# Six decoder layers on one chip: reordered first two stages, residual sums on TensorE, norms in halves, new front of the experts

### What is the reference?

```python
x = _layernorm(x + _L0_attn_ref(x, ...))            # 16 heads of 128, causal
x = _layernorm(x + _L0_xattn_ref(x, ctx_2048, ...)) # 16 q heads, 4 kv heads, 64 keys, rmsnorm of q and k
x = _layernorm(x + _L0_ffn_ref(x, ...))             # recurrent/standard fused attention, 16 heads of 16
x = _layernorm(x + _L1_attn_ref(x, ...))            # differential attention over the 32 head maps of a token
x = _layernorm(x + _L1_xattn_ref(x, ctx_2048, ...)) # 16 heads of 128, 64 keys
x = _layernorm(x + _L1_ffn_ref(x, ...))             # 32 experts of 96, top 8 of each token
...
router_logits = x @ gate_w.T                        # in _L1_ffn_ref
masked_w, _count = _masked_routing(router_logits)   # softmax over the top 8
g = jnp.einsum('th,eih->tei', x, w_gate_proj)
u = jnp.einsum('th,eih->tei', x, w_up_proj)
h = jax.nn.silu(g) * u * masked_w[:, :, None]
out = jnp.einsum('tei,ehi->th', h, w_down_proj)
```

### What was edited?

Stage one: the last context projection and the last heads' products change places, and the preparation of the context keys is in two parts. Stage two: the units go by tile first and by four heads second, the sum and norm of a tile are issued tile by tile, the last unit has a score bank of its own, and one group of folded values moves from ahead of the first query projection into the pipeline. Stages three, four and five: `x` is added by a product with the identity into the bank of the output projection, the subtraction and scaling go by halves of the columns, each half turned in a bank of its own and copied alone. Stage five's norm leaves out the scaling; the experts' first product takes the unscaled `x` as soon as its split halves are there, the router comes behind it, and the factor is applied in the logits, the SiLU and the experts' weights. Some folded products and roundings of expert weights are in other places.

The diff, cut to its core:

```diff
+
+    def summed_base(self):
+        return self.previous.summed_end() if self.previous else 0
+
+    def summed_end(self):
+        return self.summed_base() + (0 if self.added_by_product else len(self.tiles))
+
+    def add_by_product(self, pe):
+        st, t = self.st, self.tiles[0]
+        pe.matmul(self.part(t), st.ident[:], st.x[:, t, :], start=True, stop=False)
+
     def vector_sum(self, dve, i):
         st, n, t = self.st, self.base + i, self.tiles[i]
+        total = self.part(t) if self.added_by_product else st.x[:, t, :]
 
         dve.wait_ge(self.out_ready, n + 1 if self.summed_apart else self.end)
-        if self.scaled_before:
+        if self.added_by_product:
+            pass
+        elif self.scaled_before:
             dve.scalar_tensor_tensor(st.x[:, t, :], st.x[:, t, :], st.rstd[:, t:t + 1], self.part(t), ALU.mult,
                                      ALU.add).then_inc(self.summed, 1)
         else:
             dve.tensor_tensor(st.x[:, t, :], self.part(t), st.x[:, t, :], ALU.add).then_inc(self.summed, 1)
-        dve.wait_ge(self.summed, n + 1)
-        dve.bn_stats(st.stats[:, t, :], st.x[:, t, :]).then_inc(self.stats_done, 1)
+        if not self.added_by_product:
+            dve.wait_ge(self.summed, self.summed_base() + i + 1)
+        dve.bn_stats(st.stats[:, t, :], total).then_inc(self.stats_done, 1)
         dve.wait_ge(self.stats_done, n + 1)
         dve.bn_aggr(st.moments[:, t, :], st.stats[:, t, :]).then_inc(self.aggregated, 1)
         dve.wait_ge(self.aggregated, n + 1)
         if self.scale_later:
-            dve.tensor_scalar(st.x[:, t, :], st.x[:, t, :], st.moments[:, t, 0:1], None,
-                              ALU.subtract).then_inc(self.x_ready, 1)
+            for part in [tile_cols(c) for c in range(DC)] if self.halves else [slice(0, DM)]:
+                dve.tensor_scalar(st.x[:, t, part], total[:, part], st.moments[:, t, 0:1], None,
+                                  ALU.subtract).then_inc(self.x_ready, 1)
             if i < len(self.tiles) - 1:
                 return
             for j in self.tiles:
     def vector_apply(self, dve, i):
         st, n, t = self.st, self.base + i, self.tiles[i]
         dve.wait_ge(self.rstd_done, n + 1)
-        dve.tensor_scalar(st.x[:, t, :], st.x[:, t, :], st.moments[:, t, 0:1], st.rstd[:, t:t + 1],
-                          ALU.subtract, ALU.mult).then_inc(self.x_ready, 1)
+        total = self.part(t) if self.added_by_product else st.x[:, t, :]
+        for part in [tile_cols(c) for c in range(DC)] if self.halves else [slice(0, DM)]:
+            dve.tensor_scalar(st.x[:, t, part], total[:, part], st.moments[:, t, 0:1], st.rstd[:, t:t + 1],
+                              ALU.subtract, ALU.mult).then_inc(self.x_ready, 1)
 
     def vector(self, dve):
...
 
     def tensor_turn(self, pe, i):
         st, t = self.st, self.tiles[i]
-        pe.wait_ge(self.x_ready, self.base + i + 1)
+        if self.halves:
+            for c in range(DC):
+                pe.wait_ge(self.x_ready, self.ready_base() + c + 1)
+                pe.transpose(self.turns[c][:, 0:P], st.x[:, t, tile_cols(c)], st.ident[:]).then_inc(self.turned, 1)
+            return
+        pe.wait_ge(self.x_ready, self.ready_base() + i + 1)
         for c in range(DC):
             last = pe.transpose(self.turns[i][:, tile_cols(c)], st.x[:, t, tile_cols(c)], st.ident[:])
         last.then_inc(self.turned, 1)
...
             scores(h)
             if 2 <= h < HEADS - 1:
                 project(h + 1)
-            if h == HEADS - 1:
-                st.project_context(pe)
             if h % QUAD < TILES:
                 values(h // QUAD, h % QUAD)
+            if h == HEADS - 1:
+                turn_probs(h - 1)
+                weigh(h - 2)
+                project_out(h - 3)
+                st.project_context(pe)
+                continue
             if h >= 3:
                 project_out(h - 3)
                 weigh(h - 2)
                 pe.wait_ge(st.xs_lo, 1)
                 project(2)
                 weigh(0)
-        st.turn_context_values(pe)
         turn_probs(HEADS - 1)
         weigh(HEADS - 2)
         project_out(HEADS - 3)
+        st.turn_context_values(pe)
         weigh(HEADS - 1)
         project_out(HEADS - 2)
         project_out(HEADS - 1)
...
                 normalise(h)
+                if h == 0:
+                    splits.vector_halves(dve, prepared, 1)
             if h in (5, 6):
                 t = h - 5
                 dve.wait_ge(st.x_loaded, 32)
                 dve.tensor_tensor(st.x[:, t, :], st.x[:, t, :], bo[:, :], ALU.add)
-            if 1 <= h < HEADS - 3:
+            if 1 <= h < HEADS - 1:
                 splits.vector(dve, h + 1)
-            elif h > HEADS - 3 and h < HEADS + 1:
-                splits.vector(dve, h)
             if 1 < h < HEADS and h % QUAD == 1:
                 keep_v(h // QUAD)
             if h == HEADS:
                 st.prepare_context_keys(dve)
-                st.bias_context_keys(dve)
             if h >= 2:
                 keep_z(h - 2)
+            if h == HEADS - 1:
+                splits.vector(dve, h + 1)
+            if h == HEADS:
+                st.bias_context_keys(dve)
         st.average_context_keys(dve)
         n.vector(dve)
...
 
     def tensor(pe):
         def project(i):
-            g, t = divmod(i, TILES)
+            t, g = divmod(i, QUADS)
             if t == 0:
                 pe.wait_ge(*splits.arrival("ca_wq", g))
             w = splits.parts("ca_wq", g, DC, BANK)
             if i >= 2:
                 pe.wait_ge(q_ready, i - 1)
             for c, k, m, first, end in passes():
-                last = pe.matmul(qbank[t][:, :], xs[:, k, c, tile_cols(t)], w[:, m, c, :], start=first, stop=end)
+                last = pe.matmul(qbank[i % 2][:, :], xs[:, k, c, tile_cols(t)], w[:, m, c, :], start=first, stop=end)
             last.then_inc(q_projected, 1)
 
         def turn_q(i):
...
-            if i < UNITS:
-                turn_q(i)
-            if i + 2 < UNITS:
-                project(i + 2)
-            if i < UNITS:
-                scores(i)
+        project(1)
+        pe.wait_ge(vw_ready, 3)
+        pe.wait_ge(st.xs_lo, 3)
+        for i in range(UNITS - 2):
+            turn_q(i)
+            project(i + 2)
+            scores(i)
+            if i == 1:
+                fold_values(pe, 3)
             if i == 2:
-                pe.wait_ge(before.summed, before.end)
-            if 2 <= i < UNITS:
+                pe.wait_ge(before.summed, before.summed_end())
+            if i == 4:
+                pe.wait_ge(vw_ready, QUADS)
+            if i >= 2:
                 project_out(i - 2)
-            if i >= UNITS - 1 and i - UNITS + 1 < DC:
-                st.fold.tensor_project_part(pe, 0, i - UNITS + 1)
-            if 1 <= i <= UNITS:
+            if i:
                 turn_probs(i - 1)
-            if i >= UNITS:
-                project_out(i - 2)
+        turn_q(UNITS - 2)
+        project_out(UNITS - 4)
+        scores(UNITS - 2)
+        turn_q(UNITS - 1)
+        st.fold.tensor_project_part(pe, 0, 0)
+        scores(UNITS - 1)
+        turn_probs(UNITS - 3)
+        project_out(UNITS - 3)
+        turn_probs(UNITS - 2)
+        st.fold.tensor_project_part(pe, 0, 1)
+        turn_probs(UNITS - 1)
+        project_out(UNITS - 2)
+        project_out(UNITS - 1)
 
     def scalar(act):
...
+        exps(UNITS - 2)
+        keep_probsT(UNITS - 3)
+        exps(UNITS - 1)
+        keep_probsT(UNITS - 2)
+        keep_probsT(UNITS - 1)
         st.fold.scalar_project(act, 0)
 
     def vector(dve):
         def keep_q(i):
-            g = i // TILES
+            g = i % QUADS
             dve.wait_ge(q_projected, i + 1)
             if i >= 2:
...
+            if i < UNITS - 2:
                 scale_scores(i)
             if i + 1 < UNITS - 2:
                 mean_squares(i + 1)
-        n.vector(dve)
+        for t in range(TILES):
+            n.vector_sum(dve, t)
+            n.vector_apply(dve, t)
 
     def gpsimd(pool):
...
      values_dve, probs_shared, probsT_dve, qmasked_ready, scored, max_ready, exp_ready, rinv_ready, probs_ready, turned,
      probsT_ready, weighed, yT_ready, cleared) = (sem(f"ra_{x}") for x in names)
     before = st.norms[-1]
-    n = st.norm(sem, [OWN], lambda t: out[:, 0:DM], (normturn,))
-    n.scale_later = True
+    n = st.norm(sem, [OWN], lambda t: out[:, 0:DM], normturn)
+    n.scale_later = n.halves = n.added_by_product = True
...
 
     def tensor(pe):
 
-        fold.tensor_project(pe, 2)
+        fold.tensor_project_part(pe, 2, 0)
         before.tensor(pe)
-        pe.wait_ge(before.xT_ready, before.end)
         pe.wait_ge(*ring.arrival("da_wqk", 0))
...
-        for r, bank in ((0, qbank), (1, b[0])):
-            for c in range(DC):
+        for c in range(DC):
+            pe.wait_ge(before.xT_ready, before.ready_base() + c + 1)
+            for r, bank in ((1, b[0]), (0, qbank)):
```

(106 more changed lines are left out.)

105 lines of the change are left out of this document (57 added, 48 removed).

### What did one profiled run look like?

One profiled execution on the slowest core, in us unless ns is written; L12 is line 12 of the kernel. 1 busy time (PEld: TensorE's weight loads), 2 busy tenths in 40 slices (PEclk: granted clock), 3 DMA queues, 4 the chain that ended last, 5 costly groups with the idle time before them and its releaser, 6 DMA issues.

```text
span 243.9 us, 4128 instructions; the slowest of 8 cores (240.7 to 243.9 us)
## 1 busy us (share of the span) xinstructions
PE 222.4 (91%) x1349; PEld 177.6 (73%) x1350; DVE 152.5 (63%) x477; ACT 131.5 (54%) x423; POOL 95.2 (39%) x69
## 2 busy tenths in 40 slices
PE   7899999999999889989889989799989798899992
PEld 4568999999999475878764655457746565799991
DVE  0298666666756765665965599549997657633222
ACT  1544634653663456789665569523274676784220
POOL 1056644534640751623310325019324000399900
PEclk9988988898999999999999999999999999999999
DMA  5999999552241250069963120027097079920000
GB/s 144 281 277 320 177 305 336 137 171 88 89 138 38 86 172 1 3 191 264 286 247 118 61 89 0 3 97 270 32 293 279 2 239 290 332 110 3 0 0 22
DMA packets 10677, 36.52 MB, mean 150 GB/s; under 512 B 2080, under 2 KB 2976, under 8 KB 9504
## 3 DMA queue, kind: packets, MB, share of 16 engines
q1 hardware_dynamic: 10656, 36.26, 47.9%
HBM read 36.13 MB, written 0.13 MB: 149 GB/s over the span
## 4 chain that ended last, share of the span: by engine, by line
PE 50%; DVE 20%; POOL 9%; ACT 9%; issue 6%; DMA 3%; SPq 1%; POOLq 0%; DVEq 0%; ACTq 0%
PE bank L417 9%; POOL rounded L1934 8%; PE bank L775 4%; PE banks4to L473 4%; PE bank L426 3%; DMA ring<-in_sa_qk 3%; PE banks4to L462 3%; PE banks4to L442 3%; PE banks4to L793 2%; PE banks4to L451 2%; DVE area_a L1533 2%; PE banks4to L441 2%; PE bank L1079 2%; ACT area_c L1805 2%; DVE area_a L1542 1%
## 5 line engine op out<-in xcount | busy, mean ns | idle before, releaser
L197 POOL TENSOR_TENSOR rounded<-ring,rounded 128x1024 fp32r<-128x1024 f32 (+1 forms) x18 | 41.6, 2312 | 47.5 <-DVE rounded L179 35.5
L417 PE MATMUL bank<-xs,rounded 128*128 128x256 f32 x168 | 26.3, 309 | 0.0
L417 PEld LDWEIGHTS bank<-xs,rounded 128*128 128x128 f32 x168 | 23.3, 205 | 0.9
L303 POOL TENSOR_TENSOR rstd<-vareps,minus_half 128x1 f32<-128x1 f32 x8 | 4.6, 577 | 49.3 <-DVE vareps L283 28.4
L534 ACT ACTIVATE area_a<-area_a 128x128 f32<-128x128 f32 (+1 forms) x32 | 14.3, 449 | 13.4 <-DVE area_a L575 13.4
L541 ACT ACTIVATE area_a<-banks4to 128x384 f32<-128x384 f32 x16 | 7.8, 490 | 19.9 <-PE banks4to L451 19.9
L2066 DVE SCALAR_TENSOR_TENSOR area_c<-banks4to,area_c 128x96 f32<-128x96 f32 x32 | 7.9, 311 | 16.7 <-ACT area_c L2023 16.7
L1934 POOL TENSOR_TENSOR rounded<-area_a,rounded 128x768 fp32r<-128x768 f32 x10 | 18.0, 1854 | 0.0
L989 POOL TENSOR_TENSOR area_b<-area_b,minus_half 128x4 f32<-128x4 f32 x8 | 8.1, 1009 | 20.1 <-DVE area_b L937 20.0
L473 PE MATMUL banks4to<-rounded 128*128 128x256 f32 x96 | 14.8, 292 | 0.4 <-DVE rounded L595 0.4
L473 PEld LDWEIGHTS banks4to<-rounded 128*128 128x128 f32 x96 | 13.4, 198 | 1.9 <-POOL rounded L197 0.8
(11 more groups left out here) (274 smaller groups left out, 572.7 us busy)
## 6 DMA issues: line engine op xcount, KB each, us to landing
area_a<-in_ex_w SPq DMA_DIRECT2D x5, 1152.0 KB, 15.3
ring<-in_sa_qk SPq DMA_DIRECT2D x7, 512.0 KB, 13.3
ring<-in_fa_wqo SPq DMA_DIRECT2D x7, 512.0 KB, 10.0
area_b<-in_ex_w SPq DMA_DIRECT2D x3, 1152.0 KB, 9.8
ring<-in_sa_wv SPq DMA_DIRECT2D x4, 512.0 KB, 11.4
ring<-in_sa_wo SPq DMA_DIRECT2D x4, 512.0 KB, 12.5
ring<-in_ca_wq SPq DMA_DIRECT2D x4, 512.0 KB, 4.3
ring<-in_ca_wo SPq DMA_DIRECT2D x4, 512.0 KB, 3.4
```

The lines of the kernel that those rows point to most:

```text
L197: pool.tensor_tensor(self.slots[s][:, 1, part], self.ring.weights(name, index, SLOT)[:, part], self.slots[s][:, 0, part], ALU.subtract).th ...
L417: last = pe.matmul(dst, w[:, k, s, r, c, :], xs[:, m, c, :], start=first, stop=end)
```

### How long did it take before?

| what | value |
|---|---|
| time, median of 3 runs | 245.1 us (245.07 to 245.38) |
| the profiled execution | 246.04 us, span 243.9 us on its slowest core |
| spans of the 8 cores | 240.7 to 243.9 us |
| PE busy | 222.4 us, 91% of the span |
| DVE, ACT, POOL busy | 152.5, 131.5, 95.2 us |
| mean GB/s over the span | 150 |
| chain that ended last, by engine | PE 50%, DVE 20%, POOL 9%, ACT 9%, issue 6%, DMA 3% |

### What was expected?

PE, busy 91% of the span, was taken as the bound, so a shorter chain helps only where PE idles or its filler work can move. Terms of 6.7 us less 1.7 gave 5.0, so 240.1 us, between 237.6 and 242.6.

### Faster or slower?

Run time went down by 0.71%.

| what | before | after |
|---|---|---|
| median | 245.08 us (8 runs, 244.49 to 246.86) | 243.25 us (8 runs, 242.26 to 244.30) |
| ratio to before | | 0.9929, 95% interval 0.9903 to 0.9955 |
| profiled execution, span of the slowest core | 246.04 us, 243.9 us | 242.86 us, 241.1 us |
| spans of the 8 cores | 240.7 to 243.9 us | 236.9 to 241.1 us |

The kernel is faster by 0.7%, 1.8 us where 5.0 were forecast, and its time lies outside the forecast range of 237.6 to 242.6 us. The cores lie further apart than before, and the fastest gained more than the slowest.

A forecast was written before the change was run, and what follows sets the result against it.

The forecast's parts named there:

- Front and end of stage two: Stage two's new order: folded values off the front, first tile's norm off the chain, last softmaxes overlapped; 3.3 us gained.
- the folded values leaving the front: Stage two's front: folded values that ran 1.08 us ahead of the query projection move into the pipeline; 0.8 us gained.
- the first tile's norm leaving the chain: Stage two's end: by token tiles the first tile's norm is long over; 1.2 us off the chain.
- overlapping the last softmaxes: Stage two's end: the last unit's own score bank lets its softmax overlap the previous one's; 1.3 us gained.
- its strongest way to a slower kernel: Stage two: the fourth query-weight quarter's split is late and stalls the pipeline; kernel ends at 246 us; slower had chance 0.06.
- Residual sums and halves: Three norms: VectorE additions of 0.42 us leave the chain, 1.3 us; halves start first transpose and copy earlier, 0.6 us.
- Experts' front: Before the first expert product: power, copy of xT and router no longer needed ahead of it; 1.5 us of 2.7 gained.
- a give-back of 1.7 us for the whole change: Taken off the sum: moved work still runs on a nearly full PE, and expert weights' subtractions start only behind the routing.

The follow-up runs named there:

- the last pair: The changed kernel, and the same with the third group's first rounding put back behind stage five's chain, on one chip: 241.85 and 240.21 us.

### Why the direction was right and the size was wrong

The kernel got faster by 1.8 us (245.08 to 243.25), where 5.0 were forecast. The main cause of the shortfall is that two instructions which wait for weights were brought in front of work that the chain needed, each on an engine that takes its instructions in order. With both of these waits taken away the kernel reached 0.9766 of the time before (0.9718 to 0.9814), against 0.9929 for the change as built: the first wait costs 1.64 us of the time, the second 1.77 us of its stretch, together about the 3.2 us that were missing. That the repaired kernel comes out a little over the forecast, with 2.3% or 5.7 us, does not bear out the forecast's terms. It contains 1.65 us of stage one, which the forecast put at nothing, and 1.0 us of stage two (45.8 to 44.8 us), where the forecast had 3.3.

**ScalarE's wait for expert weights, which the prediction did not name.** The change rounds five parts of the expert weights ahead of stage four's squares instead of three. The fifth part belongs to the third group, whose 1152 KB transfer is issued some 10 us before that rounding's turn and lands sooner or later by core. In the profile after, it held up nothing on three cores; on the slowest it came at 184.4 us, after a wait of 3.61 us, and the squares, the transposes and the next stage all followed, so that the way from stage four's first product to stage five's was 3.5 us longer than on a core without the wait. Of these, 2.6 us are the late squares. The other 1.0 us is TensorE's clock: the engine had little to do while it waited (1.33 us busy of 4.00), and then the granted clock fell to 0.50 (1.2 GHz) for a stretch. This happened on three of the five cores that waited. The time is that of the slowest of 8 cores, so nearly every run pays. With this one rounding put back behind stage five's chain the kernel took 240.21 us, beside 241.85 us for the change as built on the same chip: 1.64 us. The rounding is still done, in a gap that ScalarE had.

**Front and end of stage two: forecast 3.3 us gained, measured 0.75 us lost.** This step of the sum failed most. The prediction gave 0.8 us for the folded values leaving the front, 1.2 us for the first tile's norm leaving the chain and 1.3 us for overlapping the last softmaxes (the units of the pipeline are four heads of one tile each). The two traces split it so:

- Front, from the first sum to the first query projection: 5.18 us before (90.66 to 95.84), 4.73 after (85.83 to 90.56). That is 0.45 us, not 0.8.
- Middle, from the first to the end of the last projection: 23.0 us before (95.84 to 118.84), 25.5 after (90.56 to 116.08). Here 2.5 us are lost. By token tiles the fourth quarter of the query weights is needed by the fourth unit; PE was through with the product ahead at 97.4 us, while the quarter's split on GpSimd still stood behind the first unit's power and ended at 98.80: PE stood 1.48 us on it. With the split taken forward into GpSimd's idle time the whole stretch fell by 1.8 us, from 46.6 to 44.8. The 0.8 us left of the 2.5 are most likely the folded values (1.0 us of products at 101.34), which fill no gap where they now are, since PE is busy 16.00 of 16.00 us right after; no run moved them alone. The prediction had this stall, but only as its strongest way to a slower kernel, and gave it no share in the sum. The trace before showed it: the split ended 7.4 us after the first projection (103.20 and 95.84), and the fourth projection, which did not need it there, started 5.9 us after (101.76).
- End, from the last projection to stage three's first product: 17.64 us before (118.84 to 136.48), 16.30 after (116.08 to 132.38). That is 1.3 us, not 2.5. From the end of the last projection to the sum that ends the stage's products it is 13.0 us before for the first tile and 12.8 after for the last; so the norm of the first tile left the chain, as forecast, and the overlap of the softmaxes, forecast at 1.3 us, added only 0.2. The 1.3 us were more than PE's whole idle time in the stretch they were taken from, 1.00 us of 8.00.

PE ran no product in the 1.48 us, although the second unit's queries, turned and copied, were ready at 98.0, 0.9 us before their end: their scores stand behind the waiting projection in PE's order. The Trainium skill, "TensorE: Matmul & The Clock Gate", "Step-by-step: what each phase is for", says that matrix products stay in program order and that only weight loads may be pulled ahead. The trace agrees: no product ran until the projection at 98.86.

**Residual sums and halves: forecast 1.9 us for three norms.** Each norm was forecast at 0.63 us, 0.43 for the sum on VectorE and 0.2 for the halves. The sum's part is right: behind the output projection's start the statistics start 0.46 us sooner in stage three and 0.48 in stage four. The sum on VectorE was 0.42 us, and statistics read from the product's bank took 0.43 us as they had from the on-chip copy. The halves' part is not: from the output projection's start to the next stage's first product it is 3.87 us before and 3.08 after in stage three, but 4.65 and 4.27 in stage four, so that behind the statistics 0.33 us were gained in one and 0.10 lost in the other. The gain in stage three is not the halves' alone: the transposes stood behind 1.94 us of folded products before, and behind 1.08 after. The whole stretches are shorter by 0.79 and 0.69 us, which is near the forecast; in stage four this is partly luck, as the rest comes from ahead of the norm. No run put these parts back alone.

**Experts' front: forecast 1.5 us, and a give-back of 1.7 us for the whole change.** The projections start 2.47 us sooner after stage five's start, the third residual sum included. Then 1.69 us are given back: the router's product (0.53 us) now stands between projections, and PE waits 1.00 us for the first hidden values. With the old front put back the two stretches together are 44.44 us instead of 43.83, so the front is worth at most 0.6 us net; up to 0.5 us of this can come from a VectorE subtraction that delayed the routing by 0.8 us in the kernel with the old front. The prediction was right that the routing moves less than the projections: the logits are read 0.73 us sooner after stage five's start (14.01 and 13.28 us), the projections 2.47. But it named the experts' weight subtractions as what is late behind it. What PE waited for were the hidden values, and they wait for the SiLU, which stands behind the routing's exponential and a table load of 1.28 us on ScalarE; from 213 to 225 us, while the subtractions ran, PE was busy 12.00 of 12.00 us. That 1.69 us equal the 1.7 us is luck: the 1.7 us were meant for the whole change, and nothing was left for the stall of stage two.

**Stage one, not in the sum.** Its end, from the last projection to the first sum, became 1.65 us shorter on every core, the largest gain that stayed: the last context projection went behind the last heads' products, and a 1.2 us wait of PE for ScalarE (the copy of the context values) disappeared. The prediction gave this part of the change nothing, without a reason. That the new order is the cause is read from the traces; no run put it back alone. At the start the change also brings ScalarE's table load for the exponential ahead of the input's landing: the load takes 1.28 us, and now ends at 2.0 us on every core instead of at 5.4 to 6.9. The Trainium skill, "ScalarE: Activation LUTs", "What ACT_TABLE_LOAD costs", gives about 1283 ns for the load, and the trace agrees. What this and the new order of VectorE at the first heads are worth was not measured alone. The way up to stage one's last projection took 73.7 us before and 72.5 after in the mean of the cores, but its clock differed too (0.87 to 0.96 before and 0.90 to 0.96 after, from 24 to 48 us), so this 1.2 us is put down to neither.

In sum, a core that did not stand on the transfer gained 3.2 us over the six stretches: 1.65 from stage one, -0.75 from stage two, 0.79 and 0.69 from stages three and four, and 0.78 net from stage five and the experts (2.47 less 1.69). Of that the slowest core gave back up to 3.5 us at the transfer.

### What carries over to other kernels?

Before an instruction that waits for a transfer is moved ahead of the chain on an in-order engine, look when that transfer lands on the latest core, not on the profiled one: a wait that costs nothing on three cores of eight cost 1.64 us of the maximum. Count behind such a wait that TensorE may come back at the lower clock; here this was 1.0 us on three cores. When a loop's order is changed, list for each operand by which unit it is now needed, and compare that with the row that produces it; here one subtraction of 2.35 us, moved 5 us forward into idle time, turned a reordering that lost 0.5 us into one that gained 1.3. Do not take more from an idle stretch than the idle time in it: 1.3 us were expected where PE was idle for 1.00, and 0.2 came.

### What did the runs show of the hardware that was not expected?

The same stretch of instructions repeats within some hundredths of a microsecond from core to core and from chip to chip: stage three took 24.47 to 24.50 us on all cores of both kernels of the last pair. In the six stretches of the kernel before and of the changed one only two things went beyond that: the wait for a transfer, and the granted clock. The clock fell on some cores and not on others that ran the same instructions with the same pauses. In the kernel before, PE was busy 1.30 of 2.00 us from 204 to 206 on core 0 and on core 1 alike; then core 1 alone fell to 0.62 and 0.52 for 4 us, and its way from the experts' first product to the last statistics took 32.04 us instead of 30.55.

Transfers of 1152 KB queued at one place differ by several microseconds between cores of one run: in the profile after the third group had landed on core 0 before its rounding's turn, by about 179.6 us, ten us after its issue, and on core 6 at 184.4 us, some 14 us after it (the transfer in the chain of waits is 14.4 us).

Splitting a 256-column operation of VectorE into two halves did not make the first half short. The subtraction of the mean took 0.35 us for 256 columns from the on-chip copy, and 0.35 us for each 128 columns from the product's bank (0.61 us for both, since they overlap); the scaling took 0.41 us whole and 0.41 us for each half. In stage four the first transpose starts 0.47 us after the scaling's start with halves as without. The halves differ from the whole in their source too, and no run separates the two.
